# W1 products of half tiles with high and low rows side by side, and their sums on VectorE

### What is the reference?

```python
E, K, CAPF = (8, 2, 1.25)
D, DFF = (256, 1024)
...
expert_in = jnp.zeros((E * cap, d), xf.dtype).at[slot_safe].set(xf[tok], mode='drop').reshape(E, cap, d)
h = jax.nn.gelu(jnp.einsum('ecd,edf->ecf', expert_in, W1) + b1[:, None, :], approximate=False)
expert_out = (jnp.einsum('ecf,efd->ecd', h, W2) + b2[:, None, :]).reshape(E * cap, d)
contrib = expert_out[jnp.where(keep, slot, 0)]
y = jnp.zeros((N, d), xf.dtype).at[tok].add(contrib * w_norm[:, None])
```

### Which lines change?

For half tiles, W1 of a chunk is done per half with four products instead of six. A product of the high weights takes high and low rows side by side as 256 columns and writes two sums next to each other; the products of the low weights add 128 columns to the first of them. A chunk now fills a whole PSUM bank (two halves, two sums, 128 rows), so the four banks hold four chunks. VectorE adds the two sums of each chunk into `h32`, and ScalarE's Gelu reads `h32` and writes it in place. TensorE may reuse a bank once its sum is done. The load of b2 is issued three steps earlier, in step 13. Whole tiles are computed as before.

```diff
+        def ps_pair(c):
+            return ps1[c % 4].rearrange("p (h k t) -> p h k t", h=2, k=2)
+        def sums_until(tile, c):
+            return FC * (tile - WHOLE) + c + 1
...
-                if st.t == HEAD:
+                if st.t == HEAD - 3:
                     sp.dma_start(b2_bc[:], b2.rearrange("(a e) d -> a e d", a=1).broadcast_to([P, E, D])).then_inc(b2_in, 16)
...
+                    def gelu_pair(q):
+                        act.wait_ge(sum_done, sums_until(st.t - off, 2 * q + 1))
+                        for c in (2 * q, 2 * q + 1):
+                            for h, cols in parts:
+                                cols = slice(c % 2 * SLOTS + cols.start, c % 2 * SLOTS + cols.stop)
+                                ins = act.activation(h32[:, q % 2, cols], h32[:, q % 2, cols], ACT.Gelu,
+                                                     bias=b1_col[:, bass.DynSlice(e[h] * FC + c, 1)],
+                                                     scale=1 / (XS * WS))
+                            ins.then_inc(gelu_done, 1)
                     def gelu(q):
+                        if st.t - off >= WHOLE:
+                            gelu_pair(q)
+                            return
...
+            def add_sums(tile, q):
+                dve.wait_ge(h_done, FC // 2 * tile + q - 1)
+                for c in (2 * q, 2 * q + 1):
+                    n = halves_of(tile)
+                    dve.wait_ge(h_psum, FC * tile + c + 1)
+                    out_h = h32[:, q % 2, c % 2 * SLOTS:c % 2 * SLOTS + n * P].rearrange("p (h t) -> p h t", h=n)
+                    dve.tensor_reduce(out_h, ps_pair(c)[:, 0:n].rearrange("p h k t -> p h t k"), AX.X, ALU.add).then_inc(sum_done, 1)
...
                     par = st.slot(off, 2)
+                    pair = st.t - off >= WHOLE
+                    if pair:
+                        add_sums(st.t - off, 0)
+                        add_sums(st.t - off, 1)
                     for q in range(FC // 2):
                         if q == 2:
                             routing_between(st)
...
                         dve.scalar_tensor_tensor(hidden[:, par, 1, cols], h32[:, q % 2, :], HS,
                                                  hidden[:, par, 0, cols], ALU.mult, ALU.subtract).then_inc(h_done, 1)
+                        if pair and q < 2:
+                            add_sums(st.t - off, q + 2)
...
+            def pair_products(tile, c):
+                if tile == WHOLE and c < 4:
+                    pe.wait_ge(gelu_done, FC * (tile - 1) + 2 * c + 2)
+                else:
+                    pe.wait_ge(sum_done, sums_until(tile, c - 4))
+                slot = tile % 4
+                for h, cols in parts_of(tile):
+                    e = experts[tile][h]
+                    for n, (dc, k) in enumerate(((0, 0), (0, 1), (1, 1), (1, 0))):
+                        w = w_block(e, k, dc * DFF + c * P, P)
+                        if k == 0:
+                            ins = pe.matmul(ps_pair(c)[:, h], w, xt[:, slot, dc::2, cols], start=n == 0, stop=n == 3)
+                        else:
+                            ins = pe.matmul(ps_pair(c)[:, h, 0], w, xt[:, slot, dc, cols], start=False, stop=False)
+                ins.then_inc(h_psum, 1)
...
                     for c in range(FC):
                         if c % 4 == 0 and st.t == off:
                             pe.wait_ge(w_lo_act, 2 * E - 1 + c // 4)
+                        if st.t - off >= WHOLE:
+                            pair_products(st.t - off, c)
+                            continue
```

More of the change, by code:

```diff
@@ L249, in build @@
         h_psum = sem("h_psum")
+        sum_done = sem("sum_done")
         gelu_done = sem("gelu_done")
```

### Where does the old version spend its time?

One profiled execution on the slowest core, in us unless ns is written; L12 is line 12 of the kernel. 1 busy time (PEld: TensorE's weight loads), 2 busy tenths in 40 slices (PEclk: granted clock), 3 DMA queues, 4 the chain that ended last, 5 costly groups with the idle time before them and its releaser, 6 DMA issues.

```text
span 1593.6 us, 50021 instructions
## 1 busy us (share of the span) xinstructions
PE 1533.3 (96%) x14511; PEld 1331.9 (84%) x14511; DVE 1002.7 (63%) x3594; ACT 995.4 (62%) x2205; POOL 844.4 (53%) x796
## 2 busy tenths in 40 slices
PE   5679999999999999999999999999999999999995
PEld 2348888888888888888888888888888888888884
DVE  5875667667666666766766666676666666543332
ACT  7865666666666666666666666666666666455552
POOL 2635656655555565665555556566555555532222
PEclk9999999999999999999999999999999999999998
DMA  8875655566565665655555577665666645533222
GB/s 290 285 144 101 119 110 119 103 118 102 107 112 100 115 119 109 119 107 109 109 107 110 99 116 118 110 119 102 116 106 107 108 93 102 103 56 42 43 39 24
DMA packets 335463, 175.96 MB, mean 110 GB/s; under 512 B 248496, under 2 KB 324848, under 8 KB 335088
## 3 DMA queue, kind: packets, MB, share of 16 engines
q1 hardware_dynamic: 274560, 86.75, 28.9%
q0 software_dynamic: 50160, 69.24, 24.6%
q10 hardware_dynamic: 10496, 16.78, 3.1%
HBM read 35.93 MB, written 87.60 MB: 78 GB/s over the span
## 4 chain that ended last, share of the span: by engine, by line
PE 91%; DMA 3%; DVE 2%; issue 2%; ACT 1%; POOL 0%; SPq 0%; POOLq 0%; DVEq 0%; ACTq 0%
PE ps_all L983 44%; PE psy L1117 43%; PE psa L983 2%; DMA out<-res,tok 1%; DMA records<-rec,dest 1%; PE psl L983 1%; DMA xta<-rec 1%; DMA w_bytes<-in_L_ffn_W 0%; POOL records L453 0%; ACT w_bytes L513 0%; PE pss L1043 0%; PE pss L1038 0%; PE ps_all L1032 0%; DMA xin<-in_x 0%; DVE stats L636 0%
## 5 line engine op out<-in xcount | busy, mean ns | idle before, releaser
L983 PE MATMUL ps_all<-xt,w_bytes 128*128 128x256 f16 (+1 forms) x6816 | 735.5, 265 | 3.6 <-DMA xt<-records 3.3
L476 POOL DMA_INDIRECT out<-res,tok x263 | 424.6, 1614 | 584.0 <-DVE res L928 472.8
L1117 PE MATMUL psy<-w_bytes,hidden 128*128 x6312 | 712.4, 273 | 1.3 <-DVE res L917 1.1
L983 PEld LDWEIGHTS ps_all<-xt,w_bytes 128*128 x6816 | 638.4, 98 | 81.5 <-issue 6.2
L1117 PEld LDWEIGHTS psy<-w_bytes,hidden 128*128 128x128 f16 x6312 | 609.9, 98 | 76.3 <-issue 1.7
L942 DVE SCALAR_TENSOR_TENSOR hidden<-h,hidden 128x512 f16<-128x512 f32 x528 | 341.7, 689 | 445.9 <-ACT hidden L601 444.9
L587 ACT ACTIVATE h<-ps_all,b_col 128x256 f32<-128x256 f32 (+1 forms) x1136 | 432.4, 459 | 239.0 <-PE ps_all L983 177.9
L453 POOL DMA_INDIRECT records<-rec,dest x256 | 270.0, 1055 | 99.8 <-issue 77.6
L601 ACT ACTIVATE hidden<-h 128x512 f16<-128x512 f32 x528 | 306.4, 642 | 0.0
L555 ACT ACTIVATE shift<-amax,gb_col 128x1 f32<-128x1 f32 x128 | 37.7, 294 | 175.6 <-DVE amax L967 174.1
L445 POOL TENSOR_SCALAR var_eps<-mv 128x1 f32<-128x1 f32 x128 | 119.8, 936 | 47.9 <-DVE mv L641 47.6
(11 more groups left out here) (138 smaller groups left out, 751.3 us busy)
## 6 DMA issues: line engine op xcount, KB each, us to landing
xin<-in_x SPq DMA_DIRECT2D x64, 256.0 KB, 3.4
out<-xin SPq DMA_DIRECT2D x128, 128.0 KB, 2.2
w_bytes<-in_L_ffn_W ACTq DMA_DIRECT2D x14, 1024.0 KB, 7.5
out<-res,tok POOLq DMA_INDIRECT x263
records<-rec,dest POOLq DMA_INDIRECT x256
xt<-records SPq DMA_TRANSPOSE x142, 4.1
hidden<-in_L_ffn_W ACTq DMA_DIRECT2D x2, 1024.0 KB, 7.4
meta<-records SPq DMA_DIRECT2D x121, 9.0 KB, 3.1
```

The costliest lines, as they stand in the source:

```text
L476: pool.indirect_dma_start(out=out, out_offset=bass.IndirectOffsetOnAxis(ap=tok[:, st.slot(off, 8), h:h + 1], axis=0), in_=res[:, slot, h, ...
L983: ins = pe.matmul(psum, a, b, start=n == 0, stop=n == len(parts) - 1)
L1117: ins = pe.matmul(psy[:, h, :], hidden[:, slot, k, c * SLOTS + h * P:c * SLOTS + (h + 1) * P], mats[h % len(mats)][kw], start=c == 0 and n ...
```

### What were the times without the change?

| | |
|---|---|
| median of 3 runs | 1591.44 us (1591.33 to 1592.56) |
| the profiled execution | 1595.31 us, span 1593.6 us |
| TensorE products | 1533.3 us busy, 96% of the span |
| TensorE weight loads | 1331.9 us, 84% |
| VectorE | 1002.7 us, 63% |
| ScalarE | 995.4 us, 62% |
| GpSimd | 844.4 us, 53% |
| chain that ended last | PE 91%; W1 (L983 into ps_all) 44%, W2 (L1117) 43% |

### What did the forecast say?

VectorE's work of 10.5 us plus 3.4 us of waits for ScalarE was to bound half-tile steps at about 14 us against 13.1; ten steps lose about 10 us, the drained end 3 to 5: 1605 us, range 1592 to 1619.

### What happened to the run time?

New time over old: 1.0129, so slower.

The changed kernel takes 1615.7 us (median of 4 runs, 1615.14 to 1616.29) against 1592.0 us (median of 4). The ratio on record is 1.0129, 95% interval 1.0113 to 1.0145. It is slower: these two medians are 23.7 us apart, the ratio stands for some 20 us, and the two profiled spans are 19.8 us apart. The experiments were run beside two later sets of the kernel before, with medians of 1594.9 us (21 runs) and 1594.7 us (13 runs); their ratios refer to these.

What follows compares the result with a forecast made beforehand.

Steps and rivals of the forecast that it cites:

- ten steps: Half-tile steps near the end: a cycle of about 14 us against 13.1 before, losing about 10 us in all.
- the last step and the drain: The drained end of the kernel: some 3 to 5 us more lost, on top of the ten steps.
- the earlier b2 load: Load of b2 issued three steps earlier: taken as worth nothing.
- VectorE and ScalarE take turns: Half-tile steps: VectorE's 10.5 us of work plus waits for ScalarE make a cycle of about 14 us.
- a sum: VectorE adding 512 PSUM values in half-tile steps: priced at 0.65 us, eight a step, 5.2 us.
- The register reads: VectorE in half-tile steps: expert registers and record copies about 1.3 us, including 0.52 us of idle before them.
- The waits for ScalarE: VectorE waits twice a half-tile step, for four Gelus (1.14 us) and one high part (0.58 us): 3.4 us in all.
- ScalarE's reading from SBUF: Gelu in half tiles reading SBUF in place of PSUM: taken as equal in time.
- The gain on TensorE, 1.5 us a step: W1 of half tiles as 32 products of 256 columns and 32 of 128: TensorE's step from 13.1 to 11.6 us.
- If TensorE stayed the limit, ten steps and a half would gain about 15 us: Half tiles: the saving of about 15 us if TensorE's shorter step of 11.6 us still set the pace.
- the other side named: Half tiles: sums nearer 0.5 us, waits partly overlapping, cycle little above 11.6 us, about 1580 us; faster by over 0.2%: 0.13.

### Why the direction was right and the loss larger than forecast

The main cause: for half tiles VectorE had to add two sums for each chunk, and its fixed order of work (four sums, wait for ScalarE, low part, two sums, low part, two sums, wait, two low parts, register reads, results) became longer than TensorE's step, 15.2 us against 13.1, over ten steps. That is shown: with the sums left out the kernel took 0.9975 of the time before instead of 1.0129; with VectorE's register reads alone moved into its waits, 0.9994; with ScalarE's order alone changed so that VectorE waits less, 1.0034.

Against the forecast of 1605 us, ten steps cost 21 us where 10 were forecast, the last step and the drain about 2.5 where 3 to 5 were, and the earlier b2 load, put at nothing, gave some 3 us back. So two of the errors took a little off the main one.

- **That VectorE and ScalarE take turns and set a longer step than TensorE did** was forecast, at about 14 us. It holds: the changed kernel's step was 15.2 us, and the chain of waits in it was VectorE's, ScalarE's and issue. The prices of VectorE's own work were near: a sum cost 0.62 us (2.47 us for four) where 0.65 was taken.
- **The register reads were mis-sized.** For registers and record copies the forecast had 1.3 us a step, and 2.2 were measured. It took the 0.5 us of idle that the kernel before showed ahead of the record copies. Ahead of the results there was a second reading of registers, hidden before under a wait for TensorE of some 1.6 us. In the changed kernel that wait had gone and 1.30 us of idle appeared. Moving both readings took 2.1 us off a step. The missing 0.9 us is most of the gap between 14 and 15.2 us.
- **The waits for ScalarE were a little short**: 1.72 us each was forecast from four Gelus and a high part, 1.96 was measured. Taking ScalarE's reading from SBUF as equal to that from PSUM missed too: four Gelus took 1.28 us from SBUF and, in most groups of the kernel before, 1.14 us from PSUM. The Trainium skill (Perfetto Trace Analysis, Optimizing Scalar/DVE Operations) puts the access overhead of a ScalarE operation at about 93 ns on SBUF and 51 ns on PSUM. By these figures four Gelus would take 0.17 us more, an estimate; the traces are near it with 0.14 us.
- **The gain on TensorE, 1.5 us a step, was not there.** It did not touch the forecast time, as VectorE's step was the longer one with it or without. The forecast priced a 128-column product at 80 ns because that was what it took in the kernel before. Both forms stream the same columns for a half chunk, 6 x 128 = 2 x 256 + 2 x 128 = 768, and W1's first half-tile step took 7.4 us with either. With the weights at fixed addresses it took 5.4 us as six products and 5.3 us as four; the six are 56 ns for each product of 128 columns. So the 80 ns was the pace of products whose weight address is computed from a register; both kernels compute four such addresses for a half chunk. The Trainium skill (TensorE: Matmul & The Clock Gate, Back-to-back issue gap) has two figures that bear on this: about 81 ns for 128 columns in a stream with weight loads, and N/2.4 + 2.5 ns for a single product of N columns, which is 56 ns for 128, an estimate. The kernel before with fixed addresses agrees with the second by its 56 ns, although there too every product had its weight load; the stream with computed addresses ran near the first.
- **"If TensorE stayed the limit, ten steps and a half would gain about 15 us"** falls with it: without the sums the kernel gained 4.0 us, of which the earlier b2 load, tried alone, is about 3. So does the other side named, 1580 us with a step near 11.6 us: without any sums TensorE's own step was still 13.1 us, so no arrangement of the sums could have brought it while the addresses were computed.
- **The b2 load was put at nothing** and is worth a ratio of 0.998 (0.9966 to 0.9994): issued alone three steps earlier, it left no trace of a 2.7 us wait of TensorE for a transposed record in the first 120 us, which stands in the trace of the kernel before. This made the loss smaller.
- **TensorE's clock** fell to 0.90 and 0.93 of full in the half-tile steps after TensorE had idled for sums. This is an effect and not the cause: TensorE's waits for sums came behind stretches at full clock, with the register reads moved the clock was back at 1.00 and so was the pace, and in the chain of waits of the changed kernel's steps no matrix product had a share above 0.4% (1480 to 1511 us).

What a computed address costs inside TensorE isn't in the records; that fixed addresses take 0.13 us off each four-product half chunk (0.46 to 0.33) is measured, the mechanism is inferred. Whether both remedies together, register reads moved into waits and ScalarE's changed order, would go below 13.06 us with computed addresses wasn't tried; without the sums the step stayed at 13.1 us, which speaks against it. Other orders of VectorE's work, with sums ahead of its waits, weren't tried either.

### What carries over to other kernels?

Before fewer, wider products are priced, count the columns that they stream: if the count is the same, as here with 768 for a half chunk, fewer products need not be faster (0.48 and 0.46 us), and the mean time of a narrow product may hold the cost of its computed address. When work is put on an engine that had slack, write down its whole order of work for one step, with the waits for its partner and the register reads that had been hidden under other waits; that sum, and not its busy share, was the new step here. Moving register reads into a wait that is there anyway recovered 21 us here without taking any work away.

### What did the runs show of the hardware?

A product of 128x128 weights with 128 columns went through every 56 ns with a weight load of its own and a fixed address, and every 80 ns with the address taken from a register. Two products of 256 columns and two of 128 took 0.33 us together with fixed addresses and 0.46 us with computed ones. At the beginning of the first half-tile step of the changed kernel, some products came at the fast pace (0.33 us a half chunk for the first few, then 0.45 to 0.49), as if they had been issued during W2's wider products; this is a guess that no run tests. Reading two expert registers and using them left VectorE idle 1.30 us ahead of the result reads, more than two sums of 512 PSUM values (0.62 us each).
